# A DLRM tower on one core: low table parts in two halves, later gather groups, and a last chunk with its bias by matmul

## What was changed

Four things are changed. The low part of a table is made in two instructions of half a table each, one ahead of each of the table's two comparisons on VectorE, where it was one instruction ahead of both; TensorE waits for the half that it needs. For this the blocks are dealt out anew, so that each half is four adjoining blocks, with ScalarE's block the last of each half. In `ORDER` the groups 1 to 3 come half a table later, the groups 7 and 8 one table earlier, and group 9 moves from behind the first fill to the end of the one-hot stage; of three groups in a row behind the third chunk's first layer two stay. In the last chunk the bias of the second layer is added by a matmul with the identity ahead of the layers, in place of a VectorE addition behind them, and ScalarE copies the transposed tiles in three pieces. The other banks of PSUM follow from that.

```diff
--- before.py
+++ after.py
@@ -32,8 +32,8 @@
 
 
 ORDER = (
-    "wwgwwgwwgwwgwwwwgwwgwwgwwwwgwwowwoog"
-    "ffffpvvgrffffpTgvv1rgvv2Tffffp1gggr2gTffffp1r2T12"
+    "wwgwwwgwwgwwgwwwgwwgwwgwwgwwwwogwwoog"
+    "ffffpvvgrffffpTgvv1rgvv2Tffffp1ggr2gTffffp1r2T12"
 )
 STEPS = {"w": "whole", "g": "group", "f": "fill", "p": "flips", "r": "ring", "T": "tiles", "1": "layer1", "2": "layer2",
          "v": "whole", "o": "late"}
@@ -102,10 +102,9 @@
     assert 2 * HALF * P == H1 and HALF * P == H2 and NF <= QUAD and NF % 2 == 1
 
     ACT_BLOCKS = 2
-    DVE_BLOCKS = BLOCKS - ACT_BLOCKS
-
-    HALVES = [list(range(h * DVE_BLOCKS // 2, (h + 1) * DVE_BLOCKS // 2)) + [DVE_BLOCKS + h] for h in range(2)]
-    assert ACT_BLOCKS == 2 and DVE_BLOCKS % 2 == 0
+
+    HALVES = [list(range(h * BLOCKS // 2, (h + 1) * BLOCKS // 2)) for h in range(2)]
+    assert ACT_BLOCKS == 2 and BLOCKS % 2 == 0
 
 
     plan = []
@@ -134,6 +133,7 @@
     LAST_WHOLE = turn_at["whole", WHOLE - 1]
     WIDE_BANKS = 6
     bank_at = [n % (WIDE_BANKS if n <= LAST_WHOLE else 2) for n in range(len(turns))]
+    assert turns[-1][0] == "tiles" and bank_at[-2:] == [1, 0]
 
     with ExitStack() as ctx:
         def sb(name, shape, dt=F32):
@@ -193,16 +193,16 @@
                            [buffer.ap[0], [QUAD + 1, NF], [QUAD, STEPS_ROUND]])
 
         def mlp_bank(c, i):
-            return turned_ps[i] if c == CHUNKS - 1 else mlp_ps[i]
+            return turned_ps[1 - i] if c == CHUNKS - 1 else mlp_ps[i]
 
         def h1_ps(c, t):
             return mlp_bank(c, t // HALF)[:, t % HALF, :]
 
         def h2_ps(c):
 
-            return mlp_bank(c, 0)[:, HALF:2 * HALF, :].rearrange("p a b -> p (a b)")
-
-        y_ps = mlp_ps[1][0:CHUNKS, 2, :]
+            return mlp_ps[c == CHUNKS - 1][:, HALF:2 * HALF, :].rearrange("p a b -> p (a b)")
+
+        y_ps = mlp_ps[1][0:CHUNKS, 0, :]
 
         id_banks = [mlp_ps[1]] + turn_banks[WIDE_BANKS - 2 * FIRST + 1:]
 
@@ -294,7 +294,7 @@
             for k in range(WHOLE):
                 if k >= TABLEBUFS:
 
-                    sp.wait_ge(lo_made, k - TABLEBUFS + 1)
+                    sp.wait_ge(lo_made, 2 * (k - TABLEBUFS + 1))
                     sp.wait_ge(dve_onehot, 2 * (k - TABLEBUFS + 1))
                     sp.wait_ge(distance_made, ACT_BLOCKS * (k - TABLEBUFS + 1))
                 if k >= FIRST:
@@ -350,12 +350,15 @@
                 k, h = x
                 low, high = columns(k)
                 ps = turn_bank(turn_at["whole", k])
-                for part, made in ((table_hi, hi_made), (table_lo, lo_made)):
-                    pe.wait_ge(made, source(k) + 1)
+                for part in (table_hi, table_lo):
+                    if part is table_hi:
+                        pe.wait_ge(hi_made, source(k) + 1)
+                    else:
+                        pe.wait_ge(lo_made, 2 * source(k) + h + 1)
                     for b in HALVES[h]:
                         if part is table_hi:
 
-                            if b < DVE_BLOCKS:
+                            if b != HALVES[h][-1]:
                                 pe.wait_ge(dve_onehot, 2 * k + h + 1)
                             else:
                                 pe.wait_ge(act_onehot, k + 1)
@@ -410,10 +413,13 @@
                     wait(pe, biased, c)
                 else:
 
-                    wait_turns(pe, len(turns) - 1)
+                    wait_turn(pe, len(turns) - 2)
+                    nc.tensor.matmul(h2_ps(c), ident[:], b2_sb[:], start=True, stop=False)
                 pe.wait_ge(tiles_copied, c + 1)
                 for t in range(T1):
                     for k in range(KT):
+                        if c == CHUNKS - 1 and t == 0 and k > 0:
+                            pe.wait_ge(tiles_copied, c + 1 + k)
                         last = nc.tensor.matmul(h1_ps(c, t), w1_sb[0:KSIZE[k], k, t * P:(t + 1) * P],
                                                 packed_t[0:KSIZE[k], k, c * P:(c + 1) * P], start=(k == 0), stop=(k == KT - 1))
                     if t % HALF == HALF - 1:
@@ -426,7 +432,7 @@
                         pe.wait_ge(dve_h1, HALF * (c + 1))
                     else:
                         pe.wait_ge(act_h1, HALF * c + t - HALF + 1)
-                    last = nc.tensor.matmul(h2_ps(c), h1_sb[:, t, :], w2_sb[:, t, :], start=(t == 0), stop=(t == T1 - 1))
+                    last = nc.tensor.matmul(h2_ps(c), h1_sb[:, t, :], w2_sb[:, t, :], start=(t == 0 and c < CHUNKS - 1), stop=(t == T1 - 1))
                 last.then_inc(layer2, 1)
 
             pe.wait_ge(ident_ready, 1)
@@ -495,9 +501,12 @@
             def layer2_(c):
 
                 dve.wait_ge(layer2, c + 1)
-                nc.vector.tensor_tensor(z_sb[:], h2_ps(c), b2_sb[:], ALU.add).then_inc(biased, 1)
-                dve.wait_ge(biased, c + 1)
-                nc.vector.scalar_tensor_tensor(z_sb[:], z_sb[:], 0.0, w3_sb[:], ALU.max, ALU.mult,
+                z = h2_ps(c)
+                if c < CHUNKS - 1:
+                    nc.vector.tensor_tensor(z_sb[:], z, b2_sb[:], ALU.add).then_inc(biased, 1)
+                    dve.wait_ge(biased, c + 1)
+                    z = z_sb[:]
+                nc.vector.scalar_tensor_tensor(z_sb[:], z, 0.0, w3_sb[:], ALU.max, ALU.mult,
                                                accum_out=y_sb[:, c:c + 1]).then_inc(y_made, 1)
 
             nc.vector.memset(rows_t[:, :, :, 0, NF:QUAD, :].rearrange("d c u i j -> d (c u) (i j)"), 0.0).then_inc(margins_zero, 1)
@@ -507,14 +516,15 @@
             nc.vector.tensor_copy(row_ps, row_no[:]).then_inc(rows_placed, 1)
             dve.wait_ge(rows_placed, 1)
 
-            def rest(k):
+            def rest(k, h):
 
                 dve.wait_ge(hi_made, k + 1)
                 dve.wait_ge(table_in[k], 16)
 
                 wait(dve, product_done, 2 * (k - PARTBUFS + 1))
-                nc.vector.tensor_tensor(table_lo[:, k % PARTBUFS, :], table_sb[:, k % TABLEBUFS, :],
-                                        table_hi[:, k % PARTBUFS, :].bitcast(F32), ALU.subtract).then_inc(lo_made, 1)
+                of = slice(HALVES[h][0] * P, (HALVES[h][-1] + 1) * P)
+                nc.vector.tensor_tensor(table_lo[:, k % PARTBUFS, of], table_sb[:, k % TABLEBUFS, of],
+                                        table_hi[:, k % PARTBUFS, of].bitcast(F32), ALU.subtract).then_inc(lo_made, 1)
 
             def onehots(k, h):
                 blocks = HALVES[h][:-1]
@@ -538,8 +548,7 @@
 
                 k, h = x[0] + AHEAD, x[1]
                 if k < WHOLE:
-                    if h == 0:
-                        rest(k)
+                    rest(k, h)
                     onehots(k, h)
 
             def late(k):
@@ -551,7 +560,8 @@
             for k in range(AHEAD):
                 onehots(k, 0)
                 onehots(k, 1)
-                rest(k)
+                rest(k, 0)
+                rest(k, 1)
             steps = {"whole": whole, "late": late, "group": group, "flips": flips, "ring": rings,
                      "layer1": layer1_, "layer2": layer2_}
             for step, x in plan:
@@ -602,7 +612,7 @@
                 wait(act, act_onehot, k)
                 low, high = columns(k)
                 for i in range(ACT_BLOCKS):
-                    b = DVE_BLOCKS + i
+                    b = HALVES[i][-1]
                     of = first_ids(k, 1) if k < FIRST else ids_wide[:, source(k) % TABLEBUFS, low:high]
                     nc.scalar.activation(distance[:, i, 0:high - low], of, ACT.Abs,
                                          bias=minus_row_no[:, b:b + 1]).then_inc(distance_made, 1)
@@ -611,7 +621,7 @@
 
                 act.wait_ge(distance_made, ACT_BLOCKS * (k + 1))
                 low, high = columns(k)
-                nc.scalar.activation(onehot[:, k % PARTBUFS, DVE_BLOCKS:BLOCKS, 0:high - low], distance[:, :, 0:high - low],
+                nc.scalar.activation(onehot[:, k % PARTBUFS, :, 0:high - low].rearrange("p (h b) n -> p h b n", h=ACT_BLOCKS)[:, :, BLOCKS // 2 - 1, :], distance[:, :, 0:high - low],
                                      ACT.Relu, bias=1.0, scale=-1.0).then_inc(act_onehot, 1)
 
             def late(k):
@@ -632,9 +642,15 @@
 
             def tiles(c):
 
+                ps = turn_banks[bank_at[turn_at["tiles", c]]]
+                if c < CHUNKS - 1:
+                    act.wait_ge(tiled, c + 1)
+                    nc.scalar.copy(packed_t[0:PAIRS, :, c * P:(c + 1) * P], ps[0:PAIRS, 0:KT, :]).then_inc(tiles_copied, 1)
+                    return
+
                 act.wait_ge(tiled, c + 1)
-                nc.scalar.copy(packed_t[0:PAIRS, :, c * P:(c + 1) * P],
-                               turn_banks[bank_at[turn_at["tiles", c]]][0:PAIRS, 0:KT, :]).then_inc(tiles_copied, 1)
+                for k in range(KT):
+                    nc.scalar.copy(packed_t[0:PAIRS, k, c * P:(c + 1) * P], ps[0:PAIRS, k, :]).then_inc(tiles_copied, 1)
 
             def layer1_(c):
```

## The computation

```python
e = jnp.stack([tbl_0[ids[:, 0]], ..., tbl_26[ids[:, 26]]], axis=1)   # 512 x 27 x 128
z = einsum('bnd,bmd->bnm', e, e)[pairs j > i]                        # 512 x 351
h = jnp.concatenate([z, dense_ctx], axis=1)                          # 512 x 367
h = jnp.maximum(h @ W_top1 + b_top1, 0.0)                            # 512 x 512
h = jnp.maximum(h @ W_top2 + b_top2, 0.0)                            # 512 x 256
y = h @ W_top3                                                       # 512 x 1
```

## Where the time went without the edit

| | before |
|---|---|
| median of 3 runs | 113.24 us (113.08 to 113.58) |
| profiled execution | 112.64 us, of which the trace spans 110.7 us |
| TensorE matmul busy | 97.9 us (88% of the span) |
| VectorE busy | 78.2 us (71%) |
| ScalarE busy | 68.1 us (61%) |
| GpSimd busy | 64.3 us (58%), nearly all of it issues of gathers |

### One profiled run, no edit

One profiled execution on the slowest core, in us unless ns is written; L12 is line 12 of the kernel. 1 busy time (PEld: TensorE's weight loads), 2 busy tenths in 40 slices (PEclk: granted clock), 3 DMA queues, 4 the chain that ended last, 5 costly groups with the idle time before them and its releaser, 6 DMA issues.

```text
span 110.7 us, 2391 instructions
## 1 busy us (share of the span) xinstructions
PE 97.9 (88%) x973; PEld 84.3 (76%) x973; DVE 78.2 (71%) x86; ACT 68.1 (61%) x111; POOL 64.3 (58%) x67
## 2 busy tenths in 40 slices
PE   4999996979799999049999999999999989988880
PEld 4596884847688887047899999999999977986860
DVE  4399999999999999916479979366132943197312
ACT  7299999979799999228397937231910195007120
POOL 2768777777786877777776777777774000000000
PEclk9999999999999999985999999999999999999999
DMA  1899968948868779996112121211122000000000
GB/s 17 328 271 393 332 176 295 244 148 281 196 218 280 134 264 161 375 349 167 49 47 56 47 65 44 67 49 53 47 64 59 1 0 0 6 0 0 6 0 1
DMA packets 6647, 14.65 MB, mean 132 GB/s; under 512 B 1686, under 2 KB 2458, under 8 KB 6636
## 3 DMA queue, kind: packets, MB, share of 16 engines
q1 hardware_dynamic: 4716, 10.56, 31.1%
q0 software_dynamic: 1920, 3.94, 12.8%
HBM read 14.49 MB, written 0.00 MB: 131 GB/s over the span
## 4 chain that ended last, share of the span: by engine, by line
PE 46%; POOL 27%; issue 9%; DMA 9%; DVE 3%; ACT 3%; SPq 0%; DVEq 0%; ACTq 0%
POOL rows L334 27%; PE prod_ps L392 14%; PE turned_ps L362 9%; DMA rows<-in_tbl,ids_sb 7%; PE prod_ps L362 6%; PE mlp_ps_dve L429 3%; PE turned_ps L417 3%; PE mlp_ps_dve L417 3%; PE mlp_ps_act L417 2%; DVE table_sb L471 2%; PE turned_ps L404 2%; PE turned_ps L375 2%; DMA ids_sb<-in_ids 2%; PE turned_ps L429 2%; ACT packed L453 1%
## 5 line engine op out<-in xcount | busy, mean ns | idle before, releaser
L334 POOL DMA_INDIRECT rows<-in_tbl,ids_sb x60 | 63.5, 1058 | 19.6 <-issue 17.7
L532 DVE TENSOR_TENSOR onehot<-ids_wide,mlp_ps_dve 128x1536 fp32r<-128x1536 int32 (+1 forms) x26 | 34.5, 1379 | 0.0
L516 DVE TENSOR_TENSOR table_lo<-table_sb,table_hi 128x1024 fp32r<-128x1024 f32 x12 | 14.6, 1220 | 5.5 <-ACT table_hi L593 5.5
L362 PE MATMUL prod_ps<-onehot,table_hi 128*128 128x512 f32 (+1 forms) x56 | 15.5, 400 | 0.0
L392 PE MATMUL prod_ps<-rows_t 128*59 128x54 f32 x512 | 15.3, 220 | 0.0
L392 PEld LDWEIGHTS prod_ps<-rows_t 128*59 128x59 f32 x512 | 14.8, 135 | 0.7 <-ACT rows_t L578 0.3
L471 DVE STREAM_TRANSPOSE table_sb<-prod_ps 128x864 f32<-128x864 f32 x8 | 8.2, 1062 | 9.8 <-PE prod_ps L392 9.1
L362 PE MATMUL prod_ps<-onehot,table_lo 128*128 128x512 f32 (+1 forms) x56 | 15.0, 392 | 0.0
L607 ACT ACTIVATE distance<-ids_wide,minus_row_no 128x512 f32<-128x512 int32 (+1 forms) x26 | 14.8, 621 | 0.1
L362 PE MATMUL turned_ps<-onehot,table_hi 128*128 128x256 f32 (+1 forms) x64 | 14.7, 355 | 0.1
L362 PE MATMUL turned_ps<-onehot,table_lo 128*128 128x256 f32 (+1 forms) x64 | 13.9, 341 | 0.0
(11 more groups left out here) (54 smaller groups left out, 107.3 us busy)
## 6 DMA issues: line engine op xcount, KB each, us to landing
table_sb<-in_tbl SPq DMA_DIRECT2D x12, 512.0 KB, 5.4
ids_wide<-in_ids_whole SPq DMA_DIRECT2D x10, 256.0 KB, 4.4
rows<-in_tbl,ids_sb POOLq DMA_INDIRECT x60, 3.9
w_sb<-in_w SPq DMA_DIRECT2D x1, 768.0 KB
w_sb<-in_w SPq DMA_DIRECT2D x1, 512.0 KB
w_sb<-in_w SPq DMA_DIRECT2D x1, 128.0 KB
b_sb<-in_b SPq DMA_DIRECT2D x1, 128.0 KB
packed_t<-in_dense SPq DMA_DIRECT2D x2, 10.0 KB
```

The costliest lines, as they stand in the source:

```text
L334: nc.gpsimd.indirect_dma_start(out=rows[:, c % ROWBUFS, slot - WHOLE, :], out_offset=None, in_=tables[slot][:, :], in_offset=bass.Indirect ...
L362: last = nc.tensor.matmul(ps[:].rearrange("d a b -> d (a b)")[:, 0:high - low], part[:, k % PARTBUFS, b * P:(b + 1) * P], onehot[:, k % PA ...
L516: nc.vector.tensor_tensor(table_lo[:, k % PARTBUFS, :], table_sb[:, k % TABLEBUFS, :], table_hi[:, k % PARTBUFS, :].bitcast(F32), ALU.subt ...
L532: nc.vector.tensor_tensor(onehot[:, k % PARTBUFS, blocks[0]:blocks[-1] + 1, 0:high - low], ids_wide[:, source(k) % TABLEBUFS, low:high].un ...
```

## Expected

TensorE's 4.03 us wait for the seventh group's gather was taken to set the end until the first fill. Gains of 4 + 0.7 + 0.46 + 0.1 = 5.3 us gave 108.0; predicted 108.2 us, range 106.6 to 112.2.

## On the chip

Run time went down by 5.8%.

The changed kernel takes 106.69 us (106.11 to 107.74) where the kernel before takes 113.16 us (112.33 to 113.58), four executions each: a ratio of 0.942, 95% interval 0.932 to 0.952. The profiled execution took 106.11 us, with a span of 104.3 us in place of 110.7.

The account below looks back on a forecast made before the run.

Parts of the forecast that it names:

- the one-hot stage: TensorE until the first fill: of 4.0 us idle and 1.6 us slow clock, 4 us counted as won.
- One wait decides the one-hot stage, and the gather behind it moves: TensorE's 4.03 us wait at 44.5 us sets the end until first fill; seventh group's gather, issued earlier, lands in time.
- How often an issue is held: GpSimd's gather issues: about one in five held, by some 0.55 us; seventh group's gather issued 2 to 2.5 us earlier.
- VectorE's pace: One-hot tables: VectorE pays about 0.07 us more per table and then sets the pace.
- waits of two groups: TensorE's groups 8 and 9, now earlier, may wait about a microsecond for their own rows.
- Groups put later wait less: Groups moved later in ORDER wait less for their gathers; no separate size given.
- The end: Third and last chunk: group copy about 0.7 us, addition 0.46, tiles about 0.1; if only the tail is won, 112.0 us.
- One group copy fewer: Third chunk: losing one of three group copies that delay ScalarE's packing wins about 0.7 us.
- the tiles in three pieces: Tiles in pieces give about 0.1 us, as the first product needs the third piece too.
- the addition replaced by a matmul: Last chunk: loses the 0.42 us addition and its handover, 0.46 us in all.
- The feared slowdown: Both halves hold an issue in every table, 0.4 us more each; gather lands 3 us later, about 115 us; slower 0.04.

## Looking back

### Why the prediction was right in its cause and too small in its size

The main cause of the gain is the shorter subtraction on VectorE, which holds up fewer of the gathers that GpSimd issues. With the halves alone the kernel took 107.60 us, 0.954 of before; with all of the change but the halves it took 111.86 us where the kernel before took 112.45 on the same chip. The whole change gave 106.69 us, 0.942 of before.

The forecast was 108.2 us, within 106.6 to 112.2, from a sum of 5.3 us won. The median came out at the fast edge of that range, and two of the four executions, at 106.11 and 106.15 us, below it. Measured in the starts of the same work in the two traces, 6.4 us were won. The term that was sized wrong most is the one-hot stage: 4.0 us in the forecast, 4.9 measured (point 3).

1. **One wait decides the one-hot stage, and the gather behind it moves: right.** Before, TensorE stood idle 4.03 us at 44.5 us for the seventh group's last gather. That gather was issued at 40.54 us in an issue held to 1.66 us, and then shared the transfer engines with the weight loads. After, it was issued at 37.05 us and the wait was gone, as it was with the halves alone. With the weight loads alone put behind that gather, the wait fell to 2.15 us and the time to 0.960 of before. So both were needed for the long wait, the late issue and the loads beside it; shorter subtractions removed it, later loads about half of it.

2. **How often an issue is held: the right form, and its size did not matter.** The estimate was one issue in five, held by some 0.55 us, and a gain of 2 to 2.5 us at the gather. With the whole change it was one in seven, held by 0.35 us, and 3.5 us; over the first 30 issues, time beyond 0.945 us each fell from 6.3 to 1.4 us. With the halves alone it was one in five, by 0.55 us, and 2.6 us, just as estimated, and the first fill started no later (55.93 against 56.05 us). So the better numbers of the whole change are luck in how issues and subtractions fall, and they bought nothing: either way the gather was there in time.

3. **Four microseconds for the one-hot stage: the step that failed; it measured 4.9.** The prediction had 4.0 us of idle time and 1.6 of slow clock to win, and took 1.6 off again for VectorE's pace and for waits of two groups (8 and 9, counted from 0) that now come earlier in the order. What there was to win was about right: 4.03 us idle, and 1.46 us of slow clock (the eight matmuls behind the wait took 3.39 us, from 48.93 to 52.32, where the eight behind the sixth group took 1.93). What was lost again was 0.6 us, not 1.6. The waits of the two groups hardly came: the last issue that the later of them needs began at 51.57 us in place of 55.72, TensorE took that group at 55.42 us with no wait for a transfer, and the other at 52.77 us after 0.12 us idle. VectorE did become the pace: it takes 4.55 us per table in place of 4.47, and was busy without a break from 7 us up to the first fill. The 0.6 us is itself a difference of two things that the prediction did not count apart. TensorE came to the seventh group 1.58 us sooner (42.94 in place of 44.52 us), and then took 2.15 us longer to the first fill, the slow clock set aside, with one group more on the way and VectorE's pace ahead of it.

4. **Groups put later wait less: true, and worth nothing up to the first fill.** With the old order and the halves, one early group still waited 1.74 us for its gather, where it waits 0.28 with the new order, and the first fill started at 55.93 us against 56.05. TensorE has that slack, since VectorE sets the pace. With the new order and the subtraction in one piece, the early waits shrank and the seventh group's grew from 4.03 to 5.20 us.

5. **The end: each term right in kind, together 0.34 us too small.** One group copy fewer ahead of ScalarE's packing of the third chunk gave 0.88 us (0.7 forecast), the tiles in three pieces 0.26 (0.1 forecast: the products start 0.30 us sooner, on the first piece, and lose 0.04 again over the others), the addition replaced by a matmul 0.46 (0.46 forecast). The bias matmul runs at 96.41 us, in the time in which TensorE waited for the tiles before; the first product behind it waits for its piece of the tiles and not for the bias. No run takes the three terms apart, but the kernel with the subtraction in one piece, whose groups there start at 87.84 us as before, shows the same three in the starts of its rows.

6. **The feared slowdown, that both halves would hold an issue in every table, did not come.** In the changed kernel a hold came every second table (at 15.97, 25.08, 34.20 and 43.28 us). Only in the last two tables ahead of the first fill each half held an issue, by 0.21 to 0.23 us, behind the gathers that mattered.

### What to carry to other kernels

When gathers are late, look at which of their issues are long and which VectorE instruction was running when they began: shortening that instruction can be worth more than moving the gathers' users. A wait for a transfer that runs beside bulk loads can hang on little: here an issue 2.6 to 3.5 us earlier removed a wait of 4.03 us, and with it the slow clock behind it; the loads put later instead halved the wait. Before reordering work to remove a wait, check whether the engine has slack there: here a wait of 1.74 us on TensorE cost nothing, since VectorE set the pace.

### What the runs showed of the hardware

In the one-hot stage an indirect gather's issue is held if it begins while VectorE subtracts two tensors that both lie in SBUF. It then ends about 0.82 us after that instruction (0.81 in the rows of the kernel before: 33.26 against 32.45 us). An issue that is already under way when a subtraction starts was not held in the changed kernel: one that began at 29.19 us, ahead of the subtraction at 29.42, took 0.94 us. One that began at 22.58 us, together with a subtraction, took 0.94 us too, and the subtraction 0.72 in place of 0.68. Comparisons, which read one operand from PSUM, held none: behind the first issue, those of the one-hot stage that began outside subtractions took 0.94 to 0.95 us. Subtractions are not the only instructions that hold: behind the first fill of the kernel before, an issue at 67.16 us took 1.25 us and ended 0.82 us after VectorE's copy of 128x832 elements within SBUF (67.00 to 67.59 us), while one that began at 68.71 us, during the copies of 32x351 elements, took 0.95.

The Trainium skill, page "SBUF — State Buffer", section "Who interferes with whom", says that a VectorE instruction with two SBUF inputs contends with a GpSimd instruction that reads SBUF, and that one with at most one such input, outside VectorE's two-port modes, does not. The traces agree for the subtractions and the comparisons: 1.66 us against 0.95, and no hold by comparisons; in which mode the copy ran that held an issue, no row shows. The same page of the Trainium skill, section "SBUF: two separate sides", says that whichever of the two starts first has the shared ports for the whole instruction, and the other blocks. The runs agree where the subtraction starts first, and for one instruction at a time: with two halves in a row the issue went through at the end of the first (1.13 us). Where the issue started first, the subtraction behind it was not blocked for its length: 0.68 us at 29.42 us.

Windows of the kernel before and of the one after, 50 to 52 us: length, busy time (instructions) of TensorE's matmuls, its weight loads, VectorE, ScalarE and GpSimd, then granted clock, DMA share and GB/s.

```profile
50.00:52.00 2.00, 2.00 (x6) 1.51 (x6) 1.22 (x2) 1.97 (x4) 1.39 (x3) 0.50 0.71 165
```

```profile
50.00:52.00 2.00, 1.72 (x12) 1.55 (x13) 2.00 (x4) 1.34 (x4) 1.60 (x2) 1.00 1.01 232
```

TensorE's granted clock fell to 0.50 (1.2 of 2.4 GHz) behind the idle 4.03 us of the kernel before. All 13 executions of that kernel on the chip of the experiments had a mean clock of 0.969 to 0.985; the four of the changed kernel were at 0.999 to 1.0. With the weights behind the gather the clock fell in one execution of five, the profiled one, behind an idle 2.15 us; how long the other four waited, and what decides, is not known. A lower mean clock need not cost time: with the halves alone one execution of four had 0.984 and took 107.60 us like the others.
